# A graph network kernel: first adjacency loaded in column blocks, and part of the last two graphs' scaling moved to ScalarE

## What was changed

The first graph's adjacency comes in four column blocks, and TensorE transposes block k+1 ahead of the aggregation's tile k. Seven matmuls on zeros instead of five come first, and one more follows the first block's transposes. ScalarE issues the loads of three of the four x tiles; the loads of the weights, biases and second graph change their order; VectorE takes over the high parts of the second and third weights. In graph B-2 ScalarE centres and scales all four tiles, in two activations each, with the mean stored negated. In graph B-1 it does so for the third tile, whose mean GpSimd negates, and issues its store; SyncE issues the store of the fourth, the last. GpSimd adds the third bias to both graphs' x ahead of their roots. New buffers and semaphores are declared for this and left out below.

```diff
@@ -37,7 +37,7 @@
 SQ = 32
 BANK = 512
 EPS = 1e-5
-WARM_UP = 5
+WARM_UP = 7
 DMA = 16
 
 ALU = mybir.AluOpType
...
@@ -205,18 +210,20 @@
                 if load:
                     load_x(r, u + SLOTS)
 
-            for t in range(MT):
-                sp.dma_start(adj_raw[0][:, t], adj_dram[0, t]).then_inc(tile_loaded[t], DMA)
-            for t, loaded in enumerate(x_tile_loaded + x_loaded[:1]):
-                sp.dma_start(x_rows[0][:, t], x_dram[0, :, t]).then_inc(loaded, DMA)
+            first_adj = adj_dram[0].rearrange("t p m -> p t m")
+            for k in range(MT):
+                cols = slice(k * P, (k + 1) * P)
+                sp.dma_start(adj_raw[0][:, :, cols], first_adj[:, :, cols]).then_inc(block_loaded[k], DMA)
+                if k == 0:
+                    sp.dma_start(x_rows[0][:, 0], x_dram[0, :, 0]).then_inc(x_tile_loaded[0], DMA)
             load_w(0, W1)
+            load_w(1, W2)
+            sp.dma_start(adj_raw[1][:], adj_dram[1].rearrange("t p m -> p t m")).then_inc(second_loaded, DMA)
             for column, bias in ((b1_col, b1), (b2_col, b2)):
                 sp.dma_start(column[:], bias.rearrange("(t p) -> p t", p=P), allow_slow_non_contiguous=True
                              ).then_inc(bias_loaded, DMA)
-            load_w(1, W2)
+            load_x(0, 1)
             load_w(2, W3)
-            sp.dma_start(adj_raw[1][:], adj_dram[1].rearrange("t p m -> p t m")).then_inc(second_loaded, DMA)
-            load_x(0, 1)
             sp.dma_start(b3_rows[:], b3.partition_broadcast(P).unsqueeze(1).broadcast_to([P, MT, F])
                          ).then_inc(b3_loaded, DMA)
             load_adj(0, 2)
@@ -224,11 +231,27 @@
             with rounds(ENGINE.SP) as r:
                 for u in range(SLOTS):
                     step(r, u, True)
-            for b in range(LOOPED, B - 1):
+            for b in range(LOOPED, B - 2):
                 step(0, b, b + SLOTS < B)
 
-            store(0, B - 1, [(1, range(2), None), LAST_PARTS[2]])
-
+            def store_scaled(b, count, tiles):
+                mine = slice(tiles.start, tiles.stop)
+                sp.wait_ge(y_scaled, count)
+                sp.dma_start(out_dram[b, :, mine], y[b % SLOTS][:, mine]).then_inc(stored[b % SLOTS], DMA)
+
+            store_scaled(B - 2, 1, range(2))
+            store_scaled(B - 2, 2, range(2, 4))
+
+            def store_last(tiles):
+                mine = slice(tiles.start, tiles.stop)
+                sp.dma_start(out_dram[B - 1, :, mine], y[(B - 1) % SLOTS][:, mine]
+                             ).then_inc(stored[(B - 1) % SLOTS], DMA)
+
+            sp.wait_ge(y_normed, 2 * (B - 2) + 2)
+            store_last(range(2))
+            sp.wait_ge(y_normed, 2 * (B - 2) + 3)
+            store_last(range(3, 4))
+            sp.wait_ge(stored[(B - 2) % SLOTS], 2 * dma_count(0, B - 2))
             sp.wait_ge(stored[(B - 1) % SLOTS], 2 * dma_count(0, B - 1 - SLOTS) + 3 * DMA)
 
...
@@ -278,10 +301,17 @@
             with rounds(ENGINE.Pool) as r:
                 for u in range(SLOTS):
                     step(r, u, True)
-            for b in range(LOOPED, B - 1):
+            for b in range(LOOPED, B - 2):
                 step(0, b, b + 2 < B)
+            bias_x(0, B - 2)
             bias_x(0, B - 1)
-            root(0, B - 1, LAST_PARTS)
+            root(0, B - 2, HALF_PARTS)
+            root(0, B - 1, LAST_PARTS[:-1], last_var, last_rstd)
+            for _, tiles, _ in LAST_PARTS[2:-1]:
+                mine = slice(tiles.start, tiles.stop)
+                nc.gpsimd.tensor_scalar(minus_mean[:, mine], mean_var[:, mine, 0], -1.0, None, ALU.mult
+                                        ).then_inc(minus_ready, 1)
+            root(0, B - 1, LAST_PARTS[-1:], last_var, last_rstd)
 
         @block.tensor
         def _(pe):
...
+                for _ in range(times):
+                    nc.tensor.matmul(acc_a[0][:], zeros[:, :P], zeros[:], start=True, stop=True)
+
+            def turn_block(k):
+
+                pe.wait_ge(block_loaded[k], DMA)
                 for j in range(MT):
-                    pe.wait_ge(tile_loaded[j], DMA)
-                    for k in range(MT):
-                        mm = nc.tensor.transpose(first_turned[k][:, j * P:(j + 1) * P],
-                                                 adj_raw[0][:, j, k * P:(k + 1) * P], ident[:])
-                        if j == MT - 1:
-                            mm.then_inc(turn_done, 1)
+                    mm = nc.tensor.transpose(first_turned[k][:, j * P:(j + 1) * P],
+                                             adj_raw[0][:, j, k * P:(k + 1) * P], ident[:])
+                mm.then_inc(turn_done, 1)
 
             def turn_second(k):
 
@@ -310,31 +343,41 @@
                                              adj_raw[1][:, j, k * P:(k + 1) * P], ident[:])
                 mm.then_inc(turn_done, 1)
 
+            def aggregate_tile(s, c, k):
+
+                x_k = [(x_hi[:, k, f * P:(f + 1) * P], x_lo[:, k, f * P:(f + 1) * P]) for f in range(FT)]
+                pe.wait_ge(adjT_hi_ready, MT * c + k + 1)
+                if k < MT - 1:
+                    for acc, (hi, lo) in zip(acc_a, x_k):
+                        nc.tensor.matmul(acc[:], hi, adjT_hi[s][:, k], start=k == 0, stop=False)
+                        nc.tensor.matmul(acc[:], lo, adjT_hi[s][:, k], start=False, stop=False)
+                    pe.wait_ge(adjT_lo_ready, MT * c + k + 1)
+                    for acc, (hi, lo) in zip(acc_a, x_k):
+                        nc.tensor.matmul(acc[:], hi, adjT_lo[s][:, k], start=False, stop=False)
+                else:
+                    pe.wait_ge(adjT_lo_ready, MT * c + k + 1)
+                    for acc, (hi, lo) in zip(acc_a, x_k):
+                        three_passes(acc[:], hi, lo, adjT_hi[s][:, k], adjT_lo[s][:, k], False, True
+                                     ).then_inc(ax_done, 1)
+
             def aggregate(r, u):
 
                 s, c = u % SLOTS, graph(r, u)
-                first_graph = isinstance(r, int) and c == 0
-                if not first_graph:
-                    pe.wait_ge(x_lo_ready, c + 1)
+                pe.wait_ge(x_lo_ready, c + 1)
                 for k in range(MT):
-                    if first_graph and k < MT - 1:
+                    aggregate_tile(s, c, k)
+
+            def aggregate_first():
+
+                turn_block(0)
+                keep_warm(1)
+                for k in range(MT):
+                    if k < MT - 1:
+                        turn_block(k + 1)
                         pe.wait_ge(x_tile_lo_ready, k + 1)
-                    elif first_graph:
+                    else:
                         pe.wait_ge(x_lo_ready, 1)
-                    x_k = [(x_hi[:, k, f * P:(f + 1) * P], x_lo[:, k, f * P:(f + 1) * P]) for f in range(FT)]
-                    pe.wait_ge(adjT_hi_ready, MT * c + k + 1)
-                    if k < MT - 1:
-                        for acc, (hi, lo) in zip(acc_a, x_k):
-                            nc.tensor.matmul(acc[:], hi, adjT_hi[s][:, k], start=k == 0, stop=False)
-                            nc.tensor.matmul(acc[:], lo, adjT_hi[s][:, k], start=False, stop=False)
-                        pe.wait_ge(adjT_lo_ready, MT * c + k + 1)
-                        for acc, (hi, lo) in zip(acc_a, x_k):
-                            nc.tensor.matmul(acc[:], hi, adjT_lo[s][:, k], start=False, stop=False)
-                    else:
-                        pe.wait_ge(adjT_lo_ready, MT * c + k + 1)
-                        for acc, (hi, lo) in zip(acc_a, x_k):
-                            three_passes(acc[:], hi, lo, adjT_hi[s][:, k], adjT_lo[s][:, k], False, True
-                                         ).then_inc(ax_done, 1)
+                    aggregate_tile(0, 0, k)
 
             def dense1(r, u):
 
...
@@ -425,19 +468,18 @@
 
 
             pe.wait_ge(zeros_ready, 1)
-            for _ in range(WARM_UP):
-                nc.tensor.matmul(acc_a[0][:], zeros[:, :P], zeros[:], start=True, stop=True)
+            keep_warm(WARM_UP)
             pe.wait_ge(ident_ready, 1)
-            turn_first()
-            aggregate(0, 0)
+            aggregate_first()
             turn_second(0)
             turn_second(1)
             pe.wait_ge(w_lo_ready, 1)
             dense1(0, 0)
-            pe.wait_ge(w_lo_ready, 3)
+            pe.wait_ge(w_lo_ready, 2)
             turn_second(2)
             turn_second(3)
             support2(0, 0)
+            pe.wait_ge(w_lo_ready, 3)
             with rounds(ENGINE.PE) as r:
                 for u in range(SLOTS):
                     step(r, u)
...
@@ -520,15 +562,17 @@
                     hi_of_turn(r, u + 2, 2)
                     hi_of_turn(r, u + 2, 3)
 
+
+            for t, loaded in enumerate(x_tile_loaded[1:] + x_loaded[:1]):
+                act.dma_start(x_rows[0][:, t + 1], x_dram[0, :, t + 1]).then_inc(loaded, DMA)
             for k in range(MT):
                 hi_of_turn(0, 0, k)
```

(97 more changed lines are left out.)

## What the kernel has to compute

```python
def _gcn_layer(x, adj, W, b):
    support = jnp.einsum('bnf,fh->bnh', x, W)
    return jnp.einsum('bnm,bmh->bnh', adj, support) + b
h = jax.nn.relu(_gcn_layer(x, adj, W1, b1))
h = jax.nn.relu(_gcn_layer(h, adj, W2, b2))
out = _gcn_layer(h, adj, W3, b3)
y = x + out
m, v = jnp.mean(y, -1, keepdims=True), jnp.var(y, -1, keepdims=True)
result = (y - m) / jnp.sqrt(v + 1e-05)
# x (16, 512, 256), adj (16, 512, 512), W (256, 256)
```

## Where the time went without the edit

| | before |
|---|---|
| median of 3 runs | 420.79 us (420.29 to 421.15) |
| profiled execution, its own time | 420.77 us |
| profiled execution, span of the trace | 419.0 us |
| TensorE busy (PE) | 408.6 us, 98% of the span |
| VectorE busy (DVE) | 308.9 us, 74% |
| ScalarE busy (ACT) | 173.7 us, 41% |
| GpSimd busy (POOL) | 102.6 us, 24% |
| mean granted TensorE clock | 0.991 of full speed |
| PE share of the chain that ended last | 95% |

### One profiled run, no edit

How to read it: one execution, slowest core, us unless ns; L and a number is a source line. 1 busy time by engine, 2 the same in 40 slices (tenths; PEclk the granted TensorE clock), 3 DMA queues, 4 the chain that set the end, 5 groups by cost and what they waited for, 6 DMA issues and landing times.

```text
span 419.0 us, 6953 instructions
## 1 busy us (share of the span) xinstructions
PE 408.6 (98%) x2533; PEld 366.8 (88%) x2533; DVE 308.9 (74%) x653; ACT 173.7 (41%) x292; POOL 102.6 (24%) x76
## 2 busy tenths in 40 slices
PE   7999999999999999999999999999999999999993
PEld 4889989898898989989898898989989898998993
DVE  3646877959788695877969687795977869685556
ACT  3526263262624516263352625426163451625230
POOL 3041222323023232212323122232302323221022
PEclk8999999999999999999999999999999999999997
DMA  7794054170713518063270804518062361101002
GB/s 225 221 168 65 1 136 66 51 150 25 152 23 115 85 50 150 3 148 50 73 127 25 169 7 122 79 50 150 25 140 37 104 100 45 55 2 50 2 2 101
DMA packets 135805, 35.06 MB, mean 84 GB/s; under 512 B 117104, under 2 KB 134768, under 8 KB 135792
## 3 DMA queue, kind: packets, MB, share of 16 engines
q1 hardware_dynamic: 135648, 34.74, 37.0%
q10 hardware_dynamic: 144, 0.13, 0.1%
HBM read 26.48 MB, written 8.39 MB: 83 GB/s over the span
## 4 chain that ended last, share of the span: by engine, by line
PE 95%; DVE 2%; DMA 1%; issue 0%; ACT 0%; SPq 0%; POOL 0%; DVEq 0%
PE acc_b L290 11%; PE acc_b L292 10%; PE acc_b L291 10%; PE acc_c L290 10%; PE acc_c L292 10%; PE acc_c L291 10%; PE acc_a L328 5%; PE acc_a L329 5%; PE acc_a L292 5%; PE acc_a L290 5%; PE acc_a L332 5%; PE acc_a L291 5%; DMA x_rows<-in_x 1%; DVE y L652 1%; DVE stats L638 0%
## 5 line engine op out<-in xcount | busy, mean ns | idle before, releaser
L240 POOL TENSOR_TENSOR x_lo<-x_rows,x_hi 128x1024 fp32r<-128x1024 f32 x15 | 36.1, 2407 | 159.7 <-DVE x_hi L598 149.0
L290 PE MATMUL acc_c<-s_hi,adjT_hi 128*128 128x256 f32 x248 | 69.5, 280 | 0.3 <-DVE s_lo L571 0.3
L291 PE MATMUL acc_c<-s_lo,adjT_hi 128*128 128x256 f32 x248 | 69.2, 279 | 0.0
L292 PE MATMUL acc_c<-s_hi,adjT_lo 128*128 128x256 f32 x248 | 69.2, 279 | 0.0
L476 ACT ACTIVATE axT_hi<-acc_a 128x512 fp32r<-128x512 f32 x32 | 19.2, 599 | 105.9 <-PE acc_a L292 104.7
L255 POOL TENSOR_TENSOR rstd<-var_eps,minus_half 128x2 f32<-128x2 f32 (+1 forms) x34 | 24.8, 730 | 146.8 <-DVE var_eps L626 142.4
L469 ACT ACTIVATE adjT_hi<-turned 128x512 fp32r<-128x512 f32 x62 | 36.6, 599 | 56.3 <-DVE turned L554 51.6
L652 DVE TENSOR_SCALAR y<-y,mean,rstd 128x256 f32<-128x256 f32 x60 | 51.1, 893 | 4.7 <-POOL rstd L255 4.7
L290 PE MATMUL acc_b<-adjT_hi,s_hi 128*128 128x512 f32 x128 | 49.8, 389 | 0.0
L292 PE MATMUL acc_b<-adjT_hi,s_lo 128*128 128x512 f32 x128 | 49.8, 389 | 0.0
L291 PE MATMUL acc_b<-adjT_lo,s_hi 128*128 128x512 f32 x128 | 49.8, 389 | 0.0
(11 more groups left out here) (83 smaller groups left out, 967.3 us busy)
## 6 DMA issues: line engine op xcount, KB each, us to landing
adj_raw<-in_adj SPq DMA_DIRECT2D x60, 256.0 KB, 4.5
out_y<-y SPq DMA_DIRECT2D x31, 256.0 KB, 2.2
x_rows<-in_x SPq DMA_DIRECT2D x15, 512.0 KB, 3.5
adj_raw<-in_adj SPq DMA_DIRECT2D x1, 1024.0 KB, 7.6
w_raw<-in_W SPq DMA_DIRECT2D x3, 256.0 KB, 5.2
x_rows<-in_x SPq DMA_DIRECT2D x4, 128.0 KB, 4.0
b_rows<-in_b SPq DMA_DIRECT2D x1, 512.0 KB, 12.8
out_y<-y SPq DMA_DIRECT2D x1, 128.0 KB, 2.3
```

What stands on the lines that cost most here:

```text
L240: nc.gpsimd.tensor_tensor(x_lo[:], x_rows[s][:], x_hi[:].bitcast(F32), ALU.subtract).then_inc(x_lo_ready, 1)
L290: nc.tensor.matmul(acc, st_hi, mv_hi, start=start, stop=False)
L291: nc.tensor.matmul(acc, st_hi, mv_lo, start=False, stop=False)
L292: return nc.tensor.matmul(acc, st_lo, mv_hi, start=False, stop=stop)
```

## Forecast, written ahead of the run

The prediction took TensorE, busy for 98% of the span, to bound almost the whole kernel, with gains only at both ends: 420.8 - 1.1 (start) - 1.1 (end) = 418.6 us, range 417.0 to 419.9 us.

## On the chip

Slower: a run takes 0.58% more time than it did.

| | before | changed |
|---|---|---|
| median of 10 runs each | 420.63 us (420.29 to 421.33) | 423.29 us (421.94 to 425.0) |
| ratio, 95% interval | | 1.0058 [1.0043, 1.0074] |
| profiled execution, its own time / span | 420.77 / 419.0 us | 423.22 / 421.4 us |

A forecast was written before the change was run, and what follows sets the result against it.

The forecast's parts named there:

- the second graph's low part of x: Before the second graph's aggregation: held on GpSimd by the transfer of `b_rows`, slack only 0.3 us, so TensorE waits there.
- The start's gain: First aggregation begins near 6.3 us, ends 2 to 3 us earlier; 1.1 us survives TensorE's wait at the second graph's `x_lo`.
- the clock would stay up at the start: First aggregation: if more zeros and fewer gaps keep the clock up, its end comes 2 to 3 us earlier.
- The end's gain: Last graph: scaling on ScalarE starts the chain of four tiles 1.1 us earlier; the last store moves by about as much.
- VectorE's four scalings of the last graph but one: From 407.45 us they keep VectorE from the last graph until 409.87 us; moving them to ScalarE gives 1.1 us.
- The strongest way to the other side: Second `x_lo` wait about 2 us, 1.2 GHz for 16 matmuls (3.2 us), `b_rows` no earlier: 421.8 us; slower, chance 0.04.

## Review

### Why the prediction was wrong

**The main cause.** In the changed kernel VectorE makes the high and the low part of the third weight, just behind the second graph's transposed adjacency, at a time when GpSimd works without a pause: the low part of x from 19.72 us, then the addition of the bias until 24.61 us. The two VectorE instructions, a copy and a subtraction, which take 0.42 and 0.69 us by themselves, took 1.48 and 2.71 us there, and they ended 0.3 and 0.5 us after a GpSimd instruction did (22.40 against 22.12 us, 25.15 against 24.61 us). TensorE, told to wait for that low part ahead of the loop, sat idle for 3.44 us. With GpSimd's addition held back until the low part was made, and nothing else changed, the two took 0.42 and 0.69 us and the kernel 419.95 us instead of 423.29. With VectorE left as slow as it was but TensorE's wait moved behind the aggregation, which does not read the third weight, the kernel took 419.3 us. So it takes both, the slow instructions and a wait placed ahead of work that doesn't need them. 20.92 us, when the copy started, plus the 1.1 us that both take undisturbed is about 22.1 us, when the low part of x came too: without the hold there would have been hardly any wait.

The Trainium skill, "SBUF — State Buffer", section "Who interferes with whom", says that VectorE and GpSimd share one pair of SBUF ports as an exclusive lock, taken by VectorE's copies in a two-port mode and, against a GpSimd instruction that reads SBUF, by VectorE instructions with two SBUF inputs. The trace agrees: the copy and the subtraction within SBUF were held, while the subtractions with one input in PSUM kept their 0.68 us in the same stretch (two in 1.28 us from 19.73 us). That the copy ran in a two-port mode is not shown by itself; its 0.42 us, against 0.69 us for the subtraction of the same size, fits it.

**The step that failed.** The prediction named the second graph's low part of x as the only thing at the start that would hold TensorE up, and its sum had no term for where the third weight is split. The change moves that from 12 us, when GpSimd is done with the first graph's x, to 21 us, beside GpSimd's work on the second graph's x, and puts a wait for it in front of the loop. In its place the runs showed this: with the wait moved, the aggregation began 0.42 us after the start of the last matmul ahead of it; in the changed kernel 3.71 us after. That is 3.3 us, and the half clock behind it cost 1.5 us more, together about the 4.7 us between the forecast 418.6 and the measured 423.29 us.

**The start's gain.** The prediction took the first aggregation to begin near 6.3 us and its end to come 2 to 3 us earlier; measured were 6.93 us and 1.5 us (its last matmul started at 13.55 us instead of 15.04). It then cut the gain to 1.1 us, because the second graph's low part of x hangs on the transfer of `b_rows`, the third bias. One trace bears that out: with TensorE's wait out of the way the aggregation began 1.1 us earlier than before (22.52 against 23.62 us), 0.15 us after the low part of x. The medians do not show that much. With the edits of the last two graphs alone the kernel took 419.75 us, with all edits and the wait moved 419.3 us, so the start gave 0.45 us there, less than the spread of either. The prediction hoped that the clock would stay up at the start, and it does not always: in the trace with GpSimd's addition held back the first aggregation's matmuls were 0.43 us apart until about 10 us, and its last matmul started at 15.44 us, later than before the change. The start's edits were never run by themselves.

**The end's gain.** Forecast 1.1 us; from the last `s_lo` to the end of the span it measured 1.13 us (12.15 to 11.02 us), and the edits of the last two graphs alone gave 420.72 to 419.75 us, a ratio of 0.998 [0.997, 0.999]. The size was right, but the reason given, VectorE's four scalings of the last graph but one, leaves out that they were held as well. Before, the first of them took 1.52 us and the others 0.40, beside GpSimd's addition of the bias from 406.42 to 408.82 us. In VectorE's records of `y` before, the view of one tile's instructions (min, median and max of their ns), this stood already, and so it did in the page before, where the mean over all 60 of them is 893 ns:

```profile
L652 DVE TENSOR_SCALAR y<-y,mean,rstd x4: 400/402/1521, 407.5 to 409.5; 128x256 f32<-128x256 f32 x4
...
L652 DVE TENSOR_SCALAR y<-y,mean,rstd 128x256 f32<-128x256 f32 x60 | 51.1, 893 | 4.7 <-POOL rstd L255 4.7
```

The change moves the scalings to ScalarE and also puts that addition 26 us earlier (in the changed kernel GpSimd's last two additions run from 380.17 to 384.97 us). Four scalings take 1.38 us when nothing holds them, as at the end of the kernel before. From 407.45 us they would thus have ended near 408.83 us (an estimate), just when the last graph's first addition starts in the kernel with the edits of the last two graphs alone. So the earlier addition by itself might have given nearly the whole 1.1 us; no run separates the two.

**The clock.** The strongest way to the other side was forecast as a wait of about 2 us for the second graph's low part of x, half clock behind it that costs 3.2 us, 421.8 us in all, at a chance of 0.04 for slower. Its form was right and its cause was not: the wait was for the weight, not for x. Its sum was off by its own condition: 421.8 us still holds the start's 1.1 us, which are gone if `b_rows` lands no earlier; without them it is 422.9 us. After 3.44 us without work TensorE was granted 0.50, the 1.2 GHz level, and the stretch to the last `s_lo` took 1.54 us longer, as only about seven matmuls ran at that pace instead of the 16 assumed. With twelve matmuls on zeros in the gap the clock stayed at 1.00 and the kernel took 422.46 us, 0.8 us less; the aggregation alone was 1.46 us shorter.

**What stays open.** The changed kernel's runs spread over 3 us (421.94 to 425.0), those of before over 1 us. With TensorE's wait moved, three runs took 418.3 to 418.7 us and three 419.9 to 420.0 us. The slow start seen in one of the four traces with the new start fits both, being 1.7 to 1.9 us later at the last matmul ahead of the second graph's aggregation (23.80 us, against 21.90 to 22.10 in the other three); but no trace of a long execution of these two kernels was kept, so it is not shown. Why TensorE starts slowly in some executions is open too.

### What to carry to other kernels

Before a VectorE instruction that copies within SBUF or reads two SBUF operands is moved, look at what GpSimd does in the new place: there it can take several times its own time (0.69 us became 2.71 us here), and the profile shows that as a long instruction with no idle time before it. Place a wait in front of the first instruction that reads the data, not in front of the loop that contains it; here this alone turned 423.3 us into 419.3 us. And add up what a change moves, not only what it is about: the end's gain came out as forecast, 1.1 us, the start's did in one trace, and the loss came from a line beside them. Last, one trace is one execution: of a start that is quick in some executions and slow in others it shows only one kind.

### What the runs showed of the hardware

- GpSimd is slowed a little too. Its addition took 2.52 us where VectorE's copy was still running as it began (22.09 us, copy until 22.40), 2.57 and 2.53 us in two other traces with the same overlap, and 2.39 us where it ran by itself.
- The record of the granted clock is no proof of full speed at the start of an execution. In the kernel with GpSimd's addition held back it is 1.00 in every microsecond from 4 to 11 us, while matmuls from 7.83 to 9.96 us were 0.43 us apart, the pace that elsewhere goes with 0.50. The distance between matmuls has to be looked at beside it.
- ScalarE's centring and scaling of a 128x256 tile took 0.50 and 0.51 us, one tile in 0.94 us, against 0.40 us for VectorE's one instruction. It lay off the path that set the end: from 416 us on, the changed kernel's chain of work that ended last runs over VectorE and GpSimd's root alone.
